# A GRU recurrence in a decoder kernel: loops of two engines unrolled, and a state transpose reordered

**Trace summary.** The page is one execution under the profiler, slowest core; times in us unless marked ns, Lnnn a source line. Parts: engine busy times, 40 slices in busy tenths (PEclk is TensorE's granted clock), DMA queues, the critical chain, the costliest instruction groups (busy, mean ns, idle before and its releaser), DMA issues.

```text
span 3089.7 us, 79373 instructions
## 1 busy us (share of the span) xinstructions
PE 2768.2 (90%) x32325; PEld 1776.6 (58%) x32325; DVE 1694.2 (55%) x5494; ACT 830.7 (27%) x2787; POOL 288.4 (9%) x681
## 2 busy tenths in 40 slices
PE   6888989899988999999988999699899889898897
PEld 3554456579765555555554665355555555555486
DVE  4645445421146666457466442267777677767743
ACT  2331133321122444310002432113322223322211
POOL 2112211020222000000111100000000000000111
PEclk9989999999998999999998999899999999999999
DMA  4000000089530000357303006511111111111186
GB/s 153 1 1 1 6 30 15 12 298 324 174 124 1 1 1 1 130 175 229 104 6 50 2 1 265 198 19 23 27 27 28 26 28 23 27 26 27 29 282 229
DMA packets 210668, 241.30 MB, mean 78 GB/s; under 512 B 152285, under 2 KB 178634, under 8 KB 199306
## 3 DMA queue, kind: packets, MB, share of 16 engines
q1 hardware_dynamic: 206446, 230.35, 23.6%
q0 software_dynamic: 3968, 7.56, 0.8%
HBM read 188.93 MB, written 56.21 MB: 79 GB/s over the span
## 4 chain that ended last, share of the span: by engine, by line
PE 50%; DVE 29%; ACT 6%; issue 6%; DMA 5%; SPq 2%; POOL 1%; DVEq 0%; POOLq 0%; ACTq 0%
PE banks L1327 6%; PE banks L952 4%; PE banks L645 4%; DVE arena L2435 3%; PE banks L845 2%; PE banks L1134 2%; PE banks L1374 2%; PE banks L1198 2%; PE banks L1210 2%; PE banks L974 2%; ACT arena L1723 2%; PE banks L586 2%; DMA arena<-whh 2%; PE banks L992 2%; ACT arena L1726 1%
## 5 line engine op out<-in xcount | busy, mean ns | idle before, releaser
L1327 PE MATMUL banks<-arena 128*32 128x384 bf16 x19200 | 833.4, 331 | 92.9 <-DVE arena L2398 91.3
L1327 PEld LDWEIGHTS banks<-arena 128*32 128x32 bf16 x19200 | 504.3, 98 | 419.6 <-DVE arena L2398 161.2
L1723 ACT ACTIVATE arena<-arena 128x64 f32<-128x64 f32 x200 | 51.3, 256 | 598.4 <-DVE arena L2440 598.4
L1134 PE MATMUL banks<-arena 128*128 128x400 f32 x512 | 178.4, 510 | 13.3 <-DMA arena<-hh 11.8
L2435 DVE STREAM_TRANSPOSE arena<-banks 128x384 f32<-128x384 f32 x200 | 112.2, 561 | 102.7 <-PE banks L1327 75.9
L645 PE MATMUL banks<-XNT,arena 128*128 128x400 f32 x384 | 148.0, 527 | 9.8 <-ACT XNT L1450 3.8
L952 PE MATMUL banks<-arena 128*100 128x256 f32 x512 | 140.1, 428 | 15.1 <-ACT arena L1643 5.0
L1134 PEld LDWEIGHTS banks<-arena 128*128 128x128 f32 x512 | 98.8, 194 | 92.9 <-DMA arena<-hh 15.0
L1439 ACT ACTIVATE arena<-banks 128x512 f32<-128x512 f32 (+2 forms) x99 | 56.1, 567 | 336.2 <-PE banks L1198 138.0
L2756 POOL TENSOR_TENSOR rstd<-rstd 100x3 f32<-100x3 f32 (+1 forms) x120 | 23.1, 193 | 1233.4 <-DVE rstd L1922 1227.0
L1967 DVE TENSOR_REDUCE arena<-banks 100x4 f32<-100x1444 f32 x64 | 106.3, 1661 | 54.8 <-PE banks L798 54.4
(11 more groups left out here) (416 smaller groups left out, 4706.7 us busy)
## 6 DMA issues: line engine op xcount, KB each, us to landing
arena<-fc SPq DMA_DIRECT2D x22, 1024.0 KB, 6.9
arena<-pj SPq DMA_DIRECT2D x22, 1024.0 KB, 5.2
arena<-gu SPq DMA_DIRECT2D x21, 1024.0 KB, 7.4
whh_parts<-arena SPq DMA_DIRECT2D x32, 576.0 KB, 3.1
arena<-whh_parts SPq DMA_DIRECT2D x32, 576.0 KB, 14.8
arena<-whh SPq DMA_DIRECT2D x128, 96.0 KB, 3.2
arena<-dn SPq DMA_DIRECT2D x21, 512.0 KB, 5.8
xw<-arena SPq DMA_DIRECT2D x4, 2400.0 KB, 8.7
```

The source lines that it names most:

```text
L1134: last = nc.tensor.matmul(u[:, 0:HALF], w, x[:, half * HALF:(half + 1) * HALF], start=i == 0, stop=i == len(parts) - 1)
L1327: last = nc.tensor.matmul(banks[32 * j:32 * j + 32, 2 * c + i, 0:384], hs_tops[:, 1 - i, ub, :], whh[:, ub, j, c, part, :], start=opens an ...
L1723: nc.scalar.activation(rz[:, c], pre[:, c], ACT.Sigmoid).then_inc(sem["rz_done"], 1)
```

**Old kernel.**

- Median of 3 runs: 3086.31 us (3085.97 to 3105.15)
- Profiled execution, its own time: 3091.86 us
- Profiled execution, span: 3089.7 us
- PE busy / DVE busy / ACT busy: 2768.2 / 1694.2 / 830.7 us
- L1327 PE matmuls of the recurrence, 19200: 833.4 us busy, 92.9 us idle just before, 91.3 of it until DVE L2398
- L2435 DVE transposes of the gates, 200: 112.2 us busy, 102.7 us idle just before
- of that idle time: until PE L1327 / put down to "issue": 75.9 us, 54 times / 25.6 us, 8 times
- First and last start of L2435: 1986.7 and 2907.8 us
- Stretch 1980 to 2910 us: PE 838.24, DVE 652.42, ACT 257.87 us busy; granted clock 0.98

**Computes.**

```python
h0 = hidden_states.mean(axis=1) @ ctx_w.T + ctx_b
xw = hidden_states @ gru_w_ih.T

def step(h, xw_t):
    hw = h @ gru_w_hh.T
    xr, xz, xn = jnp.split(xw_t, 3, axis=-1)
    hr, hz, hnn = jnp.split(hw, 3, axis=-1)
    r = jax.nn.sigmoid(xr + hr)
    z = jax.nn.sigmoid(xz + hz)
    n = jnp.tanh(xn + r * hnn)
    h_new = (1.0 - z) * n + z * h
    return (h_new, h_new)
_, hs = jax.lax.scan(step, h0, jnp.swapaxes(xw, 0, 1))
routing = jnp.swapaxes(hs, 0, 1).reshape(B, S, E, D)
...
```

**Modification.** ScalarE's and VectorE's loops over the recurrence become loops of Python, so that every step is written out in the instruction stream and the waits compare with constants. VectorE's settling memset and its semaphore clear, once per turn in lap 0, come once after lap 0; those of laps 1 to 9 stay, one per lap. The two transposes of the new state into rows stand behind the second half's chain, one after the other, with one wait on the history stores ahead of them and one signal of 2 behind them. The loops of TensorE (two steps a turn) and of SP stay.

```diff
-            with act.Fori(0, LAP // 2) as t:
+            for t in range(LAP // 2):
                 for i in range(2):
                     for c in range(2):
                         half_of(i, c, lambda a, b_: a * t + b_)
-            with act.Fori(1, LAPS) as lap:
+            for lap in range(1, LAPS):
                 for k in range(LAP):
                     for c in range(2):
                         half_of(k % 2, c, lambda a, b_: (a * LAP // 2) * lap + (a * (k // 2) + b_))
...
                     step(nc.vector.tensor_tensor(hs[:, i, us, 0:B], cand[:, c], zh[:, c], ALU.add))
                     split_state(i, c)
-                    if c == 0:
-                        dve.wait_ge(sem["l_h%d" % i], at_(64, 64))
-                    nc.vector.transpose(h_rows[:, i, c, :].rearrange("p (b k) -> p b k", b=B), hs[:, i, us, 0:B].rearrange("p k b -> p b k")).then_inc(sem["h_new"], 1)
+                dve.wait_ge(sem["l_h%d" % i], at_(64, 64))
+                for c in range(2):
+                    last = nc.vector.transpose(h_rows[:, i, c, :].rearrange("p (b k) -> p b k", b=B),
+                                               hs[:, i, 4 * c:4 * c + 4, 0:B].rearrange("p k b -> p b k"))
+                last.then_inc(sem["h_new"], 2)
...
             signal("seen_used")
-            with dve.Fori(0, LAP // 2) as t:
+            for t in range(LAP // 2):
                 for i in range(2):
                     step_of(i, lambda a, b_: a * t + b_)
-                settled()
+            settled()
             lap_tables()
...
-            with dve.Fori(1, LAPS) as lap:
-                chunk = bass.ds(lap - 1, 1)
+            for lap in range(1, LAPS):
+                chunk = slice(lap - 1, lap)
```

**Outcome.** New time over old: 0.988, so faster.

| | before | after |
|---|---|---|
| Median on the same chip | 3090.14 us (3085.97 to 3126.77, 8 runs) | 3058.12 us (3046.7 to 3071.34, 8 runs) |
| Ratio | | 0.988, 95% interval 0.984 to 0.992 |
| Profiled execution, its own time / span | 3091.86 / 3089.7 us | 3065.57 / 3063.8 us |
| First and last start of L2435 | 1986.7 and 2907.8 us | 1997.0 and 2881.9 us |
| Recurrence (last less first) | 921.1 us | 884.9 us |

The kernel is 32 us faster by the medians. A second set of executions of the changed kernel gave 3057.51 us against 3095.52 us, ratio 0.989 (0.986 to 0.992), with a recurrence of 885.1 us.

A forecast was written before the change was run, and what follows sets the result against it. The change was taken to act only in the recurrence, about 920 of 3086 us, whose 8.76 us step cycles through both VectorE and TensorE. Savings of 33 + 11 - 2 = 42 us gave 3044 us, range 3032 to 3064.

The forecast's parts named there:

- The first term: VectorE's loop turns in laps 1 to 9: 8 turns at 4.1 us each, 33 us saved.
- the second: Transpose of half 0's state moved from between the two chains: 0.15 us in perhaps 75 of 100 steps, 11 us.
- the rival named as strongest: At laps' ends, the 3.17 us is a code fetch that straight-line code pays too: 3075 or about 3110 us.
- ScalarE's loop gives nothing: In the recurrence, ScalarE's turns hide in its long waits; no saving counted for them.
- The 2 us for later stores and the history load: In the recurrence, 2 us set against the gain: later stores, and a history load perhaps just too late.

**Why the prediction was right, and where it was not.**

The kernel before took 3090.14 us and the changed one 3058.12 us (3086.31 stood ahead of the prediction, which said 3044, range 3032 to 3064, faster by over 1% with a chance of 0.86). Direction and range held. The prediction's sum was 33 us for the loop's turns, 11 for the move of the transposes, less 2 for stores and loads: 42 us. The medians fell by 32 us and the recurrence by 36.2. The first term came out as forecast; the prediction lacks a cost that ate the second, and the wide range covers that.

**The main cause: eight long branches back.** VectorE's loop over a lap had 399 instructions, and at each of its 8 turns VectorE stood still for 2.8 to 3.0 us between the branch and the next instruction. The next state came that much later, TensorE idled 3.2 us, and its granted clock fell from its upper level (2.4 GHz) to its lower (1.2 GHz) after it had come back. The prediction put 2.79 + 1.34 us on each turn, 33 us in all. Measured over the intervals that cross and follow the turns, the change brings 21.6 + 11.8 = 33.4 us of the 36.2 us by which the recurrence got shorter. Two runs show the parts by themselves. With three laps to a turn, and so 2 turns in place of 8, the recurrence fell by 27.9 us, with nothing written out. With 64 unread matmuls that kept TensorE busy while it waited at a turn, the clock stayed at the upper level, the interval across the turn stayed at 11.6 us, the one behind it fell from 10.3 to 8.8 us on average, and the recurrence by 13.1 us.

**Taking the idle time for the branch and not for a fetch that straight code would pay too.** That was the rival named as strongest, 3075 to 3110 us. It fell: in the written-out code the intervals at the laps' ends are 8.8 to 9.1 us, and with three laps to a turn the laps' ends without a branch took 8.76 us.

**ScalarE's loop gives nothing.** Right: with VectorE written out and ScalarE looped again the recurrence took 885.9 us against 884.9. Its turn over 193 instructions takes 0.26 us, at a time when it waits.

**The move, 11 us.** The prediction had a transpose of 0.15 us leave the path in some 75 steps. That was about right: with the loops kept, the move alone brings a step from 8.77 to 8.64 us and the recurrence down by 7.8 us; on top of the written-out loops it takes 10.2 us off (895.1 to 884.9 us).

**What went wrong: writing out was taken to cost nothing within a step.** The prediction has no such term, and it costs 0.13 us a step, as much as the move gives: written out without the move, a step took 8.90 us against 8.77 looped, and with both it takes 8.78 us. The multiplication behind ScalarE's sigmoid has to wait for two signals and carries one wait. In the loop, register arithmetic took the wait for VectorE's own counter, and the multiplication waited for ScalarE itself; written out, a separate wait instruction gets ScalarE's late signal and the multiplication follows it, 0.07 us later, in each half. The wait behind the tanh was separate in both kernels. When the order of the waits was exchanged at both places in the written-out kernel, the step fell from 8.78 to 8.50 us and the kernel to 0.982 of before (0.978 to 0.986), where the whole change has 0.988. With the loops kept, the transposes moved and only the tanh's wait exchanged, the step is 8.50 us as well: once the order is the same, written-out and looped steps take the same time, so the order is the whole price.

What the move and the waits leave is near nothing; the remaining 3 us of the 36 are as much as came from one step in each lap, which fell from 9.28 to 8.92 us when written out; the prediction had no such term.

**The 2 us for later stores and the history load** were a guess. In the profile after, waits for the history load ahead of a scoring operation add up to 2.7 us in 2 places. The step with the longer one (1.8 us) took 9.57 us, 0.8 us more than its neighbours, and the other took 8.78, no more than usual.

The medians fell by 32 us, the recurrence by 36. A difference of 4 is within the scatter ahead of the recurrence, told below.

**What to carry to other kernels.**

Look for a hardware loop's turn in the profile as idle time put down to "issue" at one and the same line, once per turn, and count the instructions of the body before unrolling: 267 turned in 0.3 us, 399 took 2.9. Fewer turns can bring as much as none: three laps in the body, 2 turns left, took 27.9 us off, and writing out every lap 26.0 us (both with the transposes where they were). Three laps in the body together with the move and the carried waits wasn't run. Add to such a stall what it does to the next engine's clock, here half as much again (12 to 13 us beside 22). When an operation waits for its own engine and for another one, give the waits in the order that leaves the late signal to the operation itself, and look at it again after every change from register values to constants.

**What the runs showed of the hardware.**

- **Two levels of the branch.** From the branch to the next instruction VectorE took 0.2 to 0.4 us over up to 267 instructions back and 2.8 to 3.1 us over 399, and no longer over 1193; ScalarE 0.3 us over 193 and 2.5 to 2.7 us over 575; SP 0.3 us over 294. TensorE took 0.03 to 0.04 us over 774, matmuls and weight loads counted. Where between these the step lies wasn't measured.
- **0.07 us for a late signal received by a separate wait instruction** and not by the operation: 0.101 against 0.033 us from the end of ScalarE's activation to the start of VectorE's multiplication.
- **The scatter between executions goes with TensorE's clock ahead of the recurrence.** Over the twelve profiles of these kernels the recurrence began between 1977.5 and 2014.5 us, and the half-clock time granted before that lay between 143 and 225 us, in nearly the same order (1977.5 with 143, 1986.7 with 160, 1997.0 with 181, 2014.5 with 225). No edit touches that part. Each us at the lower level goes with about 0.45 us of start (37 us for 82 us of clock). Up to the start of the recurrence, TensorE's matmuls were busy 1780.5 us in the earliest and 1815.7 us in the latest, and idle 197.0 and 198.8 us: the same matmuls took longer, and the waits did not. Why the clock falls more often in some executions wasn't found. It means that a change to the recurrence is read from the recurrence and not from one execution's total.
- **A transpose right behind a vector operation** of the chain took 0.57 us and the one behind the small transpose 0.54 (medians of half 1: 575 and 541 ns). These 0.03 us come off the 0.15 us that the move saves.
